# Full-row score matmuls, pair-wise stacks and a two-pass first projection in a two-layer transformer kernel

## The chip, the cores and the metric

The kernel runs on the eight cores of one Trainium2 chip. A core has five engines with instruction streams of their own: PE (TensorE, matrix products), DVE (VectorE), ACT (ScalarE), POOL (GpSimd) and SP (SyncE, which here only issues transfers). They wait for each other through semaphores. Core 2b and core 2b + 1 work on batch element b, each on one half of its 256 tokens; they share nothing while they run. The metric is the device time in microseconds of the slowest of the eight cores. TensorE's clock has two levels, 1.2 and 2.4 GHz; the profile gives the share that was granted.

## The reference

Two transformer layers on x (4 x 256 x 512), each an attention and a linear map with a residual and a layer norm behind each. Only the first attention matters here:

```python
q = (x @ Wq + bq)   # 32 heads of 16
k = (x @ Wk + bk)   # 8 key heads of 16, each shared by a group of 4 query heads
v = (x @ Wv + bv)
scores = einsum('bhqd,bhkd->bhqk', q, k) / sqrt(16)
scores = where(causal, scores, -1e9)
p = softmax(scores, axis=-1)
out = einsum('bhqk,bhkd->bhqd', p, v) @ Wo + bo
x = layernorm(x + out)
```

Then follow a linear map with dequantized weights, a second attention (32 heads of 128, 8 key heads, a distance-dependent bias) and a linear map with integer codes.

## The kernel before

Every product is made in three terms: an operand is split into a high part, rounded to the matmul's fp32r format, and a low part, the rest; high x high, high x low and low x high are added up in PSUM. ScalarE writes a high part (an ACTIVATE with Copy), DVE or POOL the low one (a subtraction).

**Start.** ScalarE's queue loads a first tile of the weights W0 and `first` (an identity and the biases), SP's queue two halves of the transposed x (`xt`), the other W0 tiles, `tables` and `wo`. W0 holds six tiles of 128 columns: k, q0 to q3, v. Column 16 g + d of a q tile is dimension d of group g's head. PE first does 11 `warm_up` products of 128x512 zeros (L1093), then projects tile by tile (`project0`, L1085): for each tile four chunks high x high (L1067), four low x high (L1075), four high x low (L1081), each with 256 columns, one per token. ScalarE reads a finished tile as its high part (L688), DVE makes the low part (L833) and a second copy of the high part (a cast, L835). The low parts of W0's first two tiles are DVE's, those of the last four POOL's (L618). So `terms[0..2]` hold, for all eight groups at their 16 partitions each, what a three-term product needs.

**Stacks.** SP waits until q3 has been read (L583), and then copies, in three transfers for each of eight groups (L588), 16 partitions each, the rows of a group below each other: high q, high q, low q against high k, low k, high k. A group's product then has 48 rows, and one matmul does all three terms. Behind the transfers of group 4 SP issues x, behind those of group 5 the biases, behind all of them `qv` and `qs` (the quantized linear weights), and then the first weight chunks of layer 2.

**Units.** The first attention is 16 units: eight groups for the core's own 128 queries over 256 keys (units 0 to 7), then for the context's 128 queries over 128 keys (8 to 15). The order of the groups is `GROUPS`; its first two are `UNSTACKED`: units 0 and 1 don't wait for stacks but take the three terms as matmuls of 16 rows straight from `terms` (L1118, 12 for a unit), all others use the stacks (`scores0`, L1102; L1121, four matmuls of 48 rows). A unit goes: scores on PE; minimum over the row with the mask on DVE (`unit_min`, L331); exp on ScalarE (L341); reciprocal on DVE (L348); norm on POOL (L358); transposes on PE (`unit_turn`, L391); high part on ScalarE (L399), low part on DVE (L403); value product on PE (`values0`, L1126; six matmuls of 512 columns for units of 256 keys, L1135, L1137, L1142). PE's order is written out by hand: scores of units 0, 1 and 2, then for unit n its first transposes, scores of unit n + 3, its other transposes, values of unit n - 1. Between these units stand pieces of other work at fixed places: parts of `wo`'s split on ScalarE and POOL, from unit 8 on the dequantization on DVE (L852), which reads `qv` and `qs`, from unit 10 on the projection behind the attention.

Every engine works through its list in order; an instruction that waits holds up all behind it.

Of the kernel before, what the change touches and what calls it, by code (L numbers as in the profile page):

```python
# [26 lines left out]
P = 128  # L27
# [36 lines left out]
GROUPS = (0, 2, 1, 3, 4, 5, 6, 7)  # L64
UNSTACKED = (0, 2)
# [21 lines left out]
WARM = 11  # L87
W0_DVE = 2
W0_LOADS = ((0,), (1,), (2, 3), (4, 5))
X_PARTS = 2  # L90
WF_AT = {8: 0, 9: 1, 10: 2, 11: 3}
# [28 lines left out]
def two_layers(nc, x_in, xt_in, first_in, w0_in, tables_in, qv_in, qs_in, wo0_in, bias_in, chunks_in, codes_in, out):  # L120
    root = ExitStack()
    with root:
# [10 lines left out]
        first = sb("first", [P, P + 6])  # L133
# [44 lines left out]
        W0raw = sb("W0raw", [P, 6, KC, P], F32, early_raw)  # L178
        W0h = sb("W0h", [P, 6, KC, P], F32R, early_raw)
        W0l = sb("W0l", [P, 6, KC, P], F32R, early_raw)  # L180
# [6 lines left out]
        terms = [sb(f"terms{r}", [P, GRP + 1, S], F32R, early_kv) for r in range(3)]  # L187
        stacked = sb("stacked", [P, NKV // 2, GRP + 1, S], F32R, early_kv)
        VTf = sb("VTf", [P, S], F32, early_kv)
# [13 lines left out]

        early_q = ExitStack()
# [8 lines left out]

        ident = first[:, 0:P]
# [37 lines left out]
        stack_loaded = [sem(f"stack_loaded{g}") for g in range(NKV)]  # L252
# [4 lines left out]
        a_full, a_hi, a_read, hi_copied = sem("a_full"), sem("a_hi"), sem("a_read"), sem("hi_copied")  # L257
# [307 lines left out]

        block = root.enter_context(nc.Block())

        @block.sync
        def _(sp):
            def load_w0(i):  # L570
                tiles = slice(W0_LOADS[i][0], W0_LOADS[i][-1] + 1)
                sp.dma_start(W0raw[:, tiles], w0_in[:, tiles]).then_inc(w0_loaded[i], 16)

            for i in range(X_PARTS):
                sp.dma_start(xt[:, xt_part(i)], xt_in[:, xt_part(i)]).then_inc(xt_loaded[i], 16)
            load_w0(1)
            load_w0(2)
            load_w0(3)
# [5 lines left out]
            sp.wait_ge(hi_copied, 1 + GRP)  # L584
            for g in sorted(GROUPS, key=UNSTACKED.count):
                for r in range(3):
                    row = 64 * (g % 2) + HD0 * r
                    sp.dma_start(stacked[row:row + HD0, g // 2].bitcast(F32),  # L588
                                 terms[r][HD0 * g:HD0 * (g + 1)].bitcast(F32)).then_inc(stack_loaded[g], 16)
                if g == 4:  # L590
                    sp.dma_start(X[:], x_in).then_inc(x_loaded, 16)
                if g == 5:
                    sp.dma_start(bias_b[:], bias_in.partition_broadcast(P)).then_inc(bias_loaded, 16)
# [18 lines left out]
        def _(pool):  # L612
# [3 lines left out]
            for m in range(W0_DVE, GRP + 2):  # L616
                hold(pool, w0_hi, m + 1)
                nc.gpsimd.tensor_tensor(W0l[:, m], W0raw[:, m], W0h[:, m].bitcast(F32),  # L618
                                        ALU.subtract).then_inc(w0_lo_pool, 1)
            unit_norm(pool, 0)  # L620
# [48 lines left out]
        def _(act):  # L669
# [8 lines left out]
            def w0_split(m):  # L678

                for i, tiles in enumerate(W0_LOADS):  # L680
                    if m == tiles[0]:
                        act.wait_ge(w0_loaded[i], 16)
                nc.scalar.activation(W0h[:, m], W0raw[:, m], ACT.Copy,
                                     scale=-SCALE0 if m == 0 else 1.0).then_inc(w0_hi, 1)

            def q_or_k(what, j, bias):
                bank = a_wait(what)
                nc.scalar.activation(terms[0][:, j, :], bank[:, 0:S], ACT.Identity, bias=bias).then_inc(a_hi, 1)  # L688
# [12 lines left out]
            for i in range(GRP):  # L701
                if i + 4 < 6:
                    w0_split(i + 4)
# [107 lines left out]
        def _(v):  # L811
# [31 lines left out]
            for m in range(1, W0_DVE):  # L843
                w0_split(m)
# [600 lines left out]
```

## Time and profile before

| | us |
|---|---|
| median of 3 runs (205.64 to 206.5) | 205.79 |
| profiled execution, its own time | 205.04 |
| its span, first to last instruction of the slowest core (core 0) | 203.2 |
| spans of the eight cores | 198.0 to 203.2 |
| PE busy | 184.6 (91%) |
| DVE busy | 156.6 (77%) |
| ScalarE busy | 138.8 (68%) |
| POOL busy | 105.3 (52%) |

A span is read off one execution; the time around it (1.84 us for this one) is start and end of the program. Times within the trace are counted from the span's start on the core named. The granted clock is a mean over a stretch: 0.50 means half clock throughout. A row of the timeline joins instructions of one line that follow each other, gives the time from the first's start to the last's end and, in brackets, how long the engine had been idle before and what ended it. "PEld" is the load of a stationary operand, which runs beside the products.

### The profile page before, as it was taken

To read this page: it belongs to the slowest core of one execution; us is meant where nothing else is said; L and a number is where in the kernel's file an instruction comes from. 1 tells how busy PE (TensorE), PEld (TensorE's weight loads), DVE (VectorE), ACT (ScalarE), POOL (GpSimd) and SP (SyncE) were. 2 spreads that over 40 slices of the span, in tenths; PEclk is the share of its full clock that TensorE was granted. 3 is DMA by queue.
4 is the path that set the end of the run, shared out by engine and by line. 5 is a ranking of instruction groups with operands and counts; after the bars stand their busy time and mean duration, and the time that the engine had idled before them with its cause. 6 is when DMAs were issued, how large, how long until landed. Compare 5 with 4: busy or idle time off the path is not lost. (4 is left out here: it accounts for less than half of the span.)

```text
span 203.2 us, 3250 instructions; the slowest of 8 cores (198.0 to 203.2 us)
## 1 busy us (share of the span) xinstructions
PE 184.6 (91%) x986; PEld 151.5 (75%) x986; DVE 156.6 (77%) x409; ACT 138.8 (68%) x367; POOL 105.3 (52%) x78
## 2 busy tenths in 40 slices
PE   7599799999999879699999899899999999997960
PEld 5499567787877658478789798788788878885840
DVE  0467775577878897976769966999998999897563
ACT  4374885699999866535485467997988798875200
POOL 8072476549737782463346032729585757636001
PEclk9979755599999999999999999999999999999997
DMA  6980799999960000627544650382958765000001
GB/s 152 249 296 16 88 227 206 199 284 295 313 218 2 3 3 0 205 87 202 203 166 185 213 205 0 73 332 61 313 177 287 213 203 181 27 2 0 5 0 52
DMA packets 5986, 30.19 MB, mean 149 GB/s; under 512 B 976, under 2 KB 1488, under 8 KB 3024
## 3 DMA queue, kind: packets, MB, share of 16 engines
q1 hardware_dynamic: 5536, 29.51, 48.6%
q10 hardware_dynamic: 432, 0.46, 0.8%
q8 instruction: 8, 0.13, 0.2%
q14 instruction: 10, 0.08, 0.1%
HBM read 27.74 MB, written 0.26 MB: 138 GB/s over the span
## 5 line engine op out<-in xcount | busy, mean ns | idle before, releaser
L358 POOL TENSOR_TENSOR scores_sb<-scores_sb,rowrec 128x1024 f32<-128x1024 f32 (+1 forms) x22 | 37.5, 1702 | 50.8 <-DVE rowrec L348 41.8
L341 ACT ACTIVATE scores_sb<-scores_sb,rowmin 128x256 f32<-128x256 f32 (+1 forms) x96 | 44.3, 464 | 8.3 <-DVE rowmin L331 7.6
L522 DVE TENSOR_TENSOR Wl<-raw,Wh 128x512 fp32r<-128x512 f32 x54 | 48.1, 920 | 0.0
L515 ACT ACTIVATE Wh<-raw 128x512 fp32r<-128x512 f32 x80 | 44.8, 627 | 1.9 <-PE bank L1157 1.7
L529 POOL TENSOR_TENSOR Wl<-raw,Wh 128x512 fp32r<-128x512 f32 x26 | 38.8, 1506 | 13.3 <-ACT Wh L515 13.3
L331 DVE CUSTOM_DVE_ANT_0 scores_sb<-bank,tables 128x256 f32<-128x256 f32 (+1 forms) x96 | 31.8, 374 | 12.9 <-issue 9.3
L399 ACT ACTIVATE PTh<-bank 128x512 fp32r<-128x512 f32 x40 | 22.9, 590 | 9.3 <-PE bank L391 9.2
L391 PE MATMUL bank<-first,scores_sb 128*128 128x128 f32 x160 | 26.1, 299 | 1.8 <-DVE scores_sb L364 1.2
L403 DVE TENSOR_TENSOR PTl<-bank,PTh 128x512 fp32r<-128x512 f32 x40 | 26.4, 677 | 0.5 <-ACT PTh L399 0.4
L391 PEld LDWEIGHTS bank<-first,scores_sb 128*128 128x128 f32 x160 | 20.2, 153 | 7.1 <-DVE scores_sb L364 1.9
L341 ACT ACTIVATION_READ_ACCUMULATOR scores_sb<-scores_sb,rowmin 128x1 f32 x96 | 18.2, 189 | 0.0
L435 POOL TENSOR_TENSOR rstd<-vareps,minus_half 128x1 f32<-128x1 f32 x5 | 3.7, 739 | 19.7 <-DVE vareps L1040 13.3
L1121 PE MATMUL bank<-stacked 48*128 48x256 f32 x56 | 12.2, 346 | 1.3 <-DMA stacked<-terms 1.2
L1050 PE MATMUL bank<-Wh,XTh 128*128 128x512 f32 x32 | 12.9, 404 | 0.0
L1051 PE MATMUL bank<-Wl,XTh 128*128 128x512 f32 x32 | 12.7, 396 | 0.0
L1052 PE MATMUL bank<-Wh,XTl 128*128 128x512 f32 x32 | 12.6, 394 | 0.0
L1121 PEld LDWEIGHTS bank<-stacked 48*128 48x128 f32 x56 | 9.0, 223 | 4.2 <-issue 2.3
L415 ACT ACTIVATE OTh<-bank 128x512 fp32r<-128x512 f32 x10 | 5.9, 594 | 9.0 <-PE bank L1302 8.2
L1135 PE MATMUL bank<-PTh,Vzh 128*128 128x512 f32 x24 | 11.7, 489 | 0.0
L1157 PE MATMUL bank<-Wh,OTh 128*128 128x512 f32 x40 | 11.6, 411 | 0.0
L1157 PE MATMUL bank<-Wl,OTh 128*128 128x512 f32 x40 | 11.1, 395 | 0.0
L1157 PE MATMUL bank<-Wh,OTl 128*128 128x512 f32 x40 | 11.0, 395 | 0.0
(131 smaller groups left out, 407.4 us busy)
## 6 DMA issues: line engine op xcount, KB each, us to landing
raw<-chunks_in SPq DMA_DIRECT2D x20, 1024.0 KB, 5.8
stacked<-terms SPq DMA_DIRECT2D x24, 80.0 KB, 3.7
W0raw<-w_in SPq DMA_DIRECT2D x2, 512.0 KB, 9.2
wo<-wo_in SPq DMA_DIRECT2D x1, 1024.0 KB, 12.7
qv<-q_vals_in SPq DMA_DIRECT2D x1, 1024.0 KB, 7.9
qs<-q_scales_in SPq DMA_DIRECT2D x1, 1024.0 KB, 10.6
scores_sb<-xt_in SPq DMA_DIRECT2D x2, 256.0 KB, 4.9
X<-x_in SPq DMA_DIRECT2D x1, 512.0 KB, 5.0
```

The source lines that it names most:

```text
L331: last = nc.vector.tensor_tensor_reduce(out=scores_sb[:, i, h, 0:w], in0=score_bank(n, half)[:, (h % 2) * S:(h % 2) * S + w], in1=table, s ...
L341: last = nc.scalar.activation(row, row, ACT.Exp, bias=rowmin[:, i, h:h + 1], scale=-1.0, accum_out=rowsum[:, i, h:h + 1])
L358: nc.gpsimd.tensor_tensor(view, view, scale, ALU.mult).then_inc(norm_done, 1)
L391: last = nc.tensor.transpose(turned_bank(p)[:, h * P:(h + 1) * P], scores_sb[:, n % SBUFS, h, part * P:(part + 1) * P], ident)
L399: nc.scalar.activation(PTh[:, p % PARTS, :], turned_bank(p)[:], ACT.Copy).then_inc(pt_hi, 1)
L403: nc.vector.tensor_tensor(PTl[:, p % PARTS, :], turned_bank(p)[:], PTh[:, p % PARTS, :].bitcast(F32), ALU.subtract).then_inc(pt_lo, 1)
L515: nc.scalar.activation(Wh[s][:, j, :], raw[(c - 2) % SLOTS][:, j, :], ACT.Copy).then_inc(w_hi, 1)
L522: nc.vector.tensor_tensor(Wl[s][:, j, :], raw[(c - 2) % SLOTS][:, j, :], Wh[s][:, j, :].bitcast(F32), ALU.subtract).then_inc(w_lo_dve, 1)
L529: nc.gpsimd.tensor_tensor(Wl[s][:, j, :], raw[(c - 2) % SLOTS][:, j, :], Wh[s][:, j, :].bitcast(F32), ALU.subtract).then_inc(w_lo_pool, 1)
L1050: nc.tensor.matmul(out_ap, lh, rh, start=start, stop=False)
L1121: last = nc.tensor.matmul(scores, stacked[rows, g // 2, h, t * P:(t + 1) * P], stacked[rows, g // 2, GRP, :], start=True, stop=True)
L1157: done = nc.tensor.matmul(out_ap, (xh, xh, xl)[kind][:, c, :], (wh, wl, wh)[kind][:, c, :], start=(first and i == 0), stop=(last and i == ...
```

## The change

It has four parts, all in the first layer's start.

- **Score matmuls over 128 rows.** Groups are now stacked in pairs: a pair's 32 partitions go to partitions 0 to 31 (high q, high k), 32 to 63 (high q, low k) and 64 to 95 (low q, high k) of its stack; 96 to 127 are zeros. To separate the two groups of a pair, k is stored twice, slot 0 with the odd group's rows multiplied by zero, slot 5 with the even one's (`parity`, two new columns of `first`). ScalarE makes the two masked high parts (`mask_k`), POOL the two low ones in one instruction. The stacks' rows 96 to 127 are set to zero by DVE for pairs 0 and 1, and POOL sets the whole stacks of pairs 2 and 3 to zero. Units 0 and 1 (now groups 0 and 1) use all 128 rows of `terms_hi` and `terms_lo` against `k_direct`, a k with all rows but one group's multiplied by zero: four tensor_scalar instructions on DVE (`direct_k`), for which unit 0 waits. The groups are taken in order 0 to 7.
- **Five transfers per pair** instead of six, 20 in all, in the order of pairs 1, 2, 3, 0, of 32 partitions each, with 6, 4, 2, 4 and 2 slots of 1 KB for each partition. SP waits for all masked parts and both memsets first. x follows pair 2, the biases pair 3. The casts that made a second copy of the high parts are gone.
- **First projections in two passes.** W0 and x lie in halves of the contraction: all six tiles over chunks 0 and 1 first, then all six over chunks 2 and 3. The loads come in that order, W0's in five transfers; its splits are eight pieces, five low parts on DVE, three on POOL. All of ScalarE's splits now precede its read of k. The term order within a tile is high x high, high x low, low x high.
- **Warm-up.** 13 products of zeros in place of 11 at the start, and two more behind the scores of unit 2, ahead of the first transposes.

```diff
-GROUPS = (0, 2, 1, 3, 4, 5, 6, 7)
-UNSTACKED = (0, 2)
+PAIRS = NKV // 2
+UNSTACKED = (0, 1)
+STACK_ORDER = (1, 2, 3, 0)
+TERM_DMAS = 5
-WARM = 11
-W0_DVE = 2
-W0_LOADS = ((0,), (1,), (2, 3), (4, 5))
+WARM = 13
+WARM_RAMP = 2
+W0_LOADS = ((0, (0, 1)), (0, (2, 3)), (0, (4, 5)), (1, (0, 1)), (1, (2, 3, 4, 5)))
+W0_PIECES = ((0, (0,)), (0, (1,)), (0, (2, 3)), (0, (4, 5)), (1, (0,)), (1, (1,)), (1, (2, 3)), (1, (4, 5)))
+W0_DVE = (0, 1, 2, 4, 5)
+W0_POOL = (3, 6, 7)
...
             sp.wait_ge(a_read, a_use("q3") + 1)
-            sp.wait_ge(hi_copied, 1 + GRP)
-            for g in sorted(GROUPS, key=UNSTACKED.count):
-                for r in range(3):
-                    row = 64 * (g % 2) + HD0 * r
-                    sp.dma_start(stacked[row:row + HD0, g // 2].bitcast(F32),
-                                 terms[r][HD0 * g:HD0 * (g + 1)].bitcast(F32)).then_inc(stack_loaded[g], 16)
+            sp.wait_ge(k_hi_masked, 2)
+            sp.wait_ge(k_lo_masked, 1)
+            sp.wait_ge(stack_zeroed, 2)
+            def stack(i, block, slots, terms):
+                sp.dma_start(stacked[32 * block:32 * (block + 1), i, slots].bitcast(F32),
+                             terms[32 * i:32 * (i + 1), slots].bitcast(F32)).then_inc(stack_loaded[i], 16)
+            for i in STACK_ORDER:
+                stack(i, 0, slice(0, GRP + 2), terms_hi)
+                stack(i, 1, QS, terms_hi)
+                stack(i, 1, KS, terms_lo)
+                stack(i, 2, QS, terms_lo)
+                stack(i, 2, KS, terms_hi)
...
POOL:
+            nc.gpsimd.memset(stacked[:, PAIRS // 2:].bitcast(F32), 0.0).then_inc(stack_zeroed, 1)
+            for i in W0_POOL:
...
+            hold(pool, a_read, a_use("k") + 1)
+            nc.gpsimd.tensor_tensor(terms_lo[:, KS], k_lo.bitcast(F32).unsqueeze(1).broadcast_to([P, 2, S]),
+                                    parity.unsqueeze(2).broadcast_to([P, 2, S]), ALU.mult).then_inc(k_lo_masked, 1)
...
ScalarE:
             x_split(0)
-            w0_split(0)
+            for i in range(4):
+                w0_split(i)
             x_split(1)
...
+            for i in range(4, 8):
+                w0_split(i)
...
             for i in range(GRP):
-                if i + 4 < 6:
-                    w0_split(i + 4)
-                q_or_k(f"q{i}", i, first[:, P + i:P + i + 1])
+                q_or_k(f"q{i}", terms_hi[:, 1 + i], first[:, P + i:P + i + 1])
+                if i < 2:
+                    mask_k(i)
...
DVE:
-                nc.vector.tensor_copy(terms[again][:, j, :], terms[0][:, j, :].bitcast(F32)).then_inc(hi_copied, 1)
+            def direct_k(j, r):
+                if r == 1:
+                    v.wait_ge(a_read, a_use("k") + 1)
+                nc.vector.tensor_scalar(k_direct[j][:, r], (k_hi, k_lo)[r].bitcast(F32), one_group[j], None,
+                                        ALU.mult).then_inc(direct_ready, 1)
+            nc.vector.memset(stacked[96:P, 0:PAIRS // 2].bitcast(F32), 0.0).then_inc(stack_zeroed, 1)
...
-            q_or_k("k", GRP, bk_s[:], 2, 1)
+            q_or_k("k", k_hi, k_lo, bk_s[:])
+            direct_k(0, 0)
+            direct_k(1, 0)
             for i in range(GRP):
-                q_or_k(f"q{i}", i, first[:, P + i:P + i + 1], 1, 2)
+                q_or_k(f"q{i}", terms_hi[:, 1 + i], terms_lo[:, 1 + i], first[:, P + i:P + i + 1])
+                if i < 2:
+                    direct_k(i, 1)
...
PE:
-            project0("k", 0)
-            for i in range(GRP):
-                project0(f"q{i}", i + 1)
-            project0("v", GRP + 1)
+            for part in range(X_PARTS):
+                project0("k", 0, part)
+                for i in range(GRP):
+                    project0(f"q{i}", i + 1, part)
+                project0("v", GRP + 1, part)
...
                         if direct:
-                            for i, (q, k) in enumerate(((0, 0), (0, 1), (2, 0))):
-                                last = nc.tensor.matmul(scores, terms[q][own_rows, h, t * P:(t + 1) * P],
-                                                        terms[k][own_rows, GRP, :], start=(i == 0), stop=(i == 2))
-                            continue
-                        last = nc.tensor.matmul(scores,
-                                                stacked[rows, g // 2, h, t * P:(t + 1) * P],
-                                                stacked[rows, g // 2, GRP, :], start=True, stop=True)
+                            last = three(scores, terms_hi[:, 1 + h, cols], terms_lo[:, 1 + h, cols], k_direct[g][:, 0],
+                                         k_direct[g][:, 1], True, True)
+                        else:
+                            last = nc.tensor.matmul(scores, stacked[:, g // 2, 1 + h, cols],
+                                                    stacked[:, g // 2, (g % 2) * (GRP + 1)], start=True, stop=True)
...
             scores0(1)
             scores0(2)
+            warm_up(WARM_RAMP)
             for n in range(FIRST1):
```

`GRP` is 4, `QS` slots 1 to 4 (the heads' q), `KS` slots 0 and 5 (the two masked k); `three` issues the three terms.

## Rows read from the trace of the kernel before

**Rows 1.** Page: granted clock in 40 slices, tenths; then one window of PE, core 0.

```profile
PEclk9979755599999999999999999999999999999997
...
24.00:40.00 16.00, 15.47 (x52) 0.50 0.97 195
```

**Rows 2.** View of all cores: span and mean granted clock.

```profile
core 0: 203.2 us, clock 0.943
...
core 3: 198.0 us, clock 0.968
core 4: 202.8 us, clock 0.952
```

**Rows 3.** Timeline of PE, core 0: start us, us, engine, line, operation, count, idle before.

```profile
18.92 1.68 PE L1118 MATMUL bank<-terms 16*128 16x256 f32 x12
...
23.77 1.22 PE L1121 MATMUL bank<-stacked 48*128 48x256 f32 x4 [1.17 <-DMA stacked<-terms]
...
35.52 1.22 PE L1121 MATMUL bank<-stacked 48*128 48x256 f32 x4
...
40.70 0.73 PE L1121 MATMUL bank<-stacked 48*128 48x256 f32 x4
...
43.78 0.74 PE L1121 MATMUL bank<-stacked 48*128 48x256 f32 x4
```

**Rows 4.** Timeline of PE on core 3, then on core 4: anchors T and S.

```profile
16.75 1.69 PE L1118 MATMUL bank<-terms 16*128 16x256 f32 x12
...
35.55 0.73 PE L1121 MATMUL bank<-stacked 48*128 48x256 f32 x4
...
21.43 1.68 PE L1118 MATMUL bank<-terms 16*128 16x256 f32 x12
...
40.35 0.73 PE L1121 MATMUL bank<-stacked 48*128 48x256 f32 x4
```

**Rows 5.** Windows of PE, core 3: stretch, us, busy us (count), granted clock, DMA share, GB/s.

```profile
6.00:7.00 1.00, 0.17 (x2) 1.00 0.93 292
21.00:22.00 1.00, 0.84 (x4) 0.70 0.82 92
```

**Rows 6.** Timeline of PE and ScalarE, core 0, then ScalarE, core 4: projections and splits.

```profile
18.36 0.63 PE L1081 MATMUL bank<-XTl,W0h 128*128 128x256 f32 x4
...
10.76 1.15 ACT L683 ACTIVATE W0h<-W0raw 128x512 fp32r<-128x512 f32 x2 [1.04 <-DMA W0raw<-w_in]
...
12.46 0.63 ACT L683 ACTIVATE W0h<-W0raw 128x512 fp32r<-128x512 f32 x1 [0.19 <-DMA W0raw<-w_in]
...
13.54 0.62 ACT L683 ACTIVATE W0h<-W0raw 128x512 fp32r<-128x512 f32 x1
```

**Rows 7.** Timeline of POOL, core 0: norms of units 0 and 1.

```profile
23.28 1.89 POOL L358 TENSOR_TENSOR scores_sb<-scores_sb,rowrec 128x1024 f32<-128x1024 f32 x1 [6.61 <-DVE rowrec L348]
...
26.41 1.89 POOL L358 TENSOR_TENSOR scores_sb<-scores_sb,rowrec 128x1024 f32<-128x1024 f32 x1
```

**Rows 8.** Transfers: SP timeline, core 0; landing times of the stacks; an issue of the page.

```profile
18.90 6.52 SPq L588 DMA_DIRECT2D stacked<-terms  x9
...
DMA to landing us min/median/max: 2.7/3.7/5.4
...
qs<-q_scales_in SPq DMA_DIRECT2D x1, 1024.0 KB, 10.6
```

**Rows 9.** Timeline of DVE, core 0: first reader of qv and qs.

```profile
57.15 0.69 DVE L852 SCALAR_TENSOR_TENSOR qv<-qv,qs 128x512 f32<-128x512 int32 x1
```

**Rows 10.** Timeline of DVE, then POOL, core 0: memsets, low parts, casts, splits.

```profile
L835 DVE CAST terms<-terms x5: 278/983/1410, 12.8 to 18.5; 128x256 fp32r<-128x256 f32 x5
...
18.12 0.48 DVE L833 SCALAR_TENSOR_TENSOR terms<-bank,first,terms 128x256 fp32r<-128x256 f32 x1 [0.71 <-ACT terms L688]
...
0.74 2.02 POOL L613 MEMSET Vzh<- 128x2304 f32 x1 [0.29 <-POOLq L1425]
...
11.54 5.13 POOL L618 TENSOR_TENSOR W0l<-W0raw,W0h 128x512 fp32r<-128x512 f32 x4 [6.80 <-ACT W0h L683]
```

More of the change, by code:

```diff
@@ L690, in _, with w0_split @@
-            act.dma_start(W0raw[:, 0:1], w0_in[:, 0:1]).then_inc(w0_loaded[0], 16)
+            def w0_split(i):
+                part, tiles = w0_piece(i)
+                for j, (load_part, load_tiles) in enumerate(W0_LOADS):
+                    if part == load_part and tiles.start == load_tiles[0]:
+                        act.wait_ge(w0_loaded[j], 16)
+                nc.scalar.activation(W0h[:, part, tiles], W0raw[:, part, tiles], ACT.Copy,
+                                     scale=-SCALE0 if tiles.start == 0 else 1.0).then_inc(w0_hi, 1)
@@ L847, in wf_split @@
+            w0_split(5)
             def wf_split(i):
@@ L1085, in project0, with wait_w0_lo, wait_w0_hi @@
-            def project0(what, m):
-                bank = a_bank(what)
-                hi_hi(bank, m)
-                lo_hi(bank, m)
-                hi_lo(bank, m)
+            def wait_w0_lo(part, m):
+                i = [part == p and m in tiles for p, tiles in W0_PIECES].index(True)
+                if i in W0_DVE:
+                    pe.wait_ge(w0_lo, W0_DVE.index(i) + 1)
+                else:
+                    pe.wait_ge(w0_lo_pool, W0_POOL.index(i) + 1)
+            def wait_w0_hi(part, m):
+                pe.wait_ge(w0_hi, [part == p and m in tiles for p, tiles in W0_PIECES].index(True) + 1)
@@ new lines, in project0 @@
+            def project0(what, m, part):
+                bank = banks[A_BANK[a_use(what)]]
+                pe.wait_ge(x_hi, part + 1)
+                wait_w0_hi(part, m)
+                for c in range(HC):
+                    nc.tensor.matmul(bank[:, 0:S], W0h[:, part, m, c, :], XTh[:, part * HC + c, :],
+                                     start=(part == 0 and c == 0), stop=False)
+                pe.wait_ge(x_lo, part + 1)
+                for c in range(HC):
+                    nc.tensor.matmul(bank[:, 0:S], W0h[:, part, m, c, :], XTl[:, part * HC + c, :],
+                                     start=False, stop=False)
+                wait_w0_lo(part, m)
+                for c in range(HC):
+                    last = nc.tensor.matmul(bank[:, 0:S], W0l[:, part, m, c, :], XTh[:, part * HC + c, :],
+                                            start=False, stop=(part == X_PARTS - 1 and c == HC - 1))
+                if part == X_PARTS - 1:
+                    last.then_inc(a_full, 1)
```

148 lines of the change are left out of this document (71 added, 77 removed).

## The prediction

> **What bounds the kernel now.** I began with the page's clock row: TensorE's granted clock sinks from about 25 to 40 us and is full nearly everywhere else [rows 1]. Then the view of all cores: their spans differ by 5 us, and the core with the lowest mean clock is the slowest, the one with the highest the fastest [rows 2]. To see where they part I read the timeline of PE on several cores and took three anchors: T, where the first score matmuls of unit 0 start (L1118); S, where those of unit 6 start (the fifth group of L1121 that a unit issues); and the end. Core 0 has T 18.92, S 40.70, end 203.2; core 3 has 16.75, 35.55, 198.0; core 4 has 21.43, 40.35, 202.8 [rows 2, 3, 4]. From S to the end it is 162.5, 162.45 and 162.45 us, and the other five cores give 162.4 to 162.5 as well. So the span is T + D + 162.45, with D = S - T, and nothing behind S makes a core slow or fast. T + D is 40.7 on core 0, 40.35 on core 4, 35.55 on core 3.
>
> D is 18.8 us on core 3 and 18.9 on core 4, but 21.8 on core 0. All of it hangs on the clock. A unit whose PE work is at full clock takes 3.08 us (40.70 to 43.78); at half clock, which lasted here until 40, it took 5.2 us (35.52 to 40.70), and four score matmuls 1.22 instead of 0.74 us [rows 3]. The clock fell near the first stacked scores on each core and came back before 35.55 on core 3 and only near 40 on core 0. What let it fall: on core 3 PE idled 0.83 of the microsecond from 6 on, between 128-row matmuls, and the clock stayed at 1.00; in the one from 21 on, after four microseconds of matmuls of 16 rows, it was down to 0.70 although PE was busy for 0.84 of it [rows 5]. And from 24 to 40 core 0's PE is busy for 15.47 of 16 us [rows 1]: it alternates transposes, 48-row score matmuls and (from unit 0's values on) 128-row ones, and the clock stays at half. So thin matmuls and transposes seem to hold no clock; full-row ones do.
>
> **The change, part by part.** (1) Rows. Twenty-four direct score matmuls of 16 rows and 56 stacked ones of 48 become 128-row ones. They have the same 256 columns: 12 of 16 rows take 1.68 us, 4 of 48 rows 0.74 [rows 3], 4 of 128 rows 0.63 [rows 6]. So the edit costs PE nothing (bounds 0 to -0.1 us for each four), and its gain is the clock alone.
>
> (2) D at full clock. Unit 0 is turned at T + 6.3, when POOL has normalized it (23.28 + 1.89 = 25.17, T + 6.25); POOL then does its split and the norm of unit 1, which ends at T + 9.4 (26.41 + 1.89 - 18.92) [rows 7]. From there PE's 3.08 us per unit rule: units 1 and 2 bring PE to T + 15.55, and scores of unit 6 follow the first transposes, 0.53 on: D = 16.1. That is 2.7 us below cores 3 and 4, 5.7 below core 0.
>
> (3) Stacks. Before, unit 2's scores waited for 3 transfers, issued from 18.90 on at 0.72 us each (9 in 6.52), and started at T + 4.85. Now they wait for a pair's 5: 5 x 0.6 to 0.72 = 3.0 to 3.6 us, plus a landing of 2.7 to 5.4 [rows 8], so T + 5.7 to T + 9. I take T + 6.2: today the third issue ends at 18.90 + 3 x 0.72 = 21.1 and the scores start 2.65 later, and 3.6 + 2.65 = 6.2. The direct matmuls end at T + 3.6, so PE idles 2.6 us where it idled 1.17: this may let the clock fall on some cores even so. Behind the wait stand scores of unit 2 (0.5), two warm-up matmuls (0.45 at full clock, 0.85 at half) and the first turn, at T + 7.3 in place of 6.3; POOL's chain to T + 9.4 hides nearly all of it. Pair 2 (10 transfers) lands at T + 6.5 + 3.7 = 10.2 where unit 4's scores come at T + 9.9; pair 3, behind X, at T + 10.4 + 3.7 to 5.4 = 14.1 to 15.8, before S at 16.1. Tight, worth 0.3 us; if a pair lands 2 us late, those 2 us are on the path. What stands behind them in SP's queue (qv, qs) goes out near T + 14.5, after 22 transfers instead of 26, and lands 8 to 10.6 later [rows 8], near 45, ahead of its first reader, which comes at 57.15 today [rows 9] and some 4 us earlier then.
> For the clock I add 0.8 us: it falls on some cores in that gap, and scores, warm-ups and scores again (all 128 rows) bring it back, mostly under POOL's chain; 0.8 is a third of the 2.7 that cores 3 and 4 lose. D = 16.1 + 0.3 + 0.8 = 17.2; bounds 16.1 and 21.8.
>
> (4) Projections and T. The two passes need half the loads before PE has work for all six tiles; 13 warm-ups instead of 11 (some 0.4 us each) end at about 7, and shorten the pause behind which the clock fell here (the 7 at 10 to 15 us [rows 1]). The total of loads is the same, so the last one, L, lands as now: by 12.46 on core 0 (where ScalarE waited for it) and by 13.54 at the latest on core 4 [rows 6]; I take 13.4. Behind it, now, stand two splits of ScalarE (1.15 for two), then the read of k (0.5, as DVE's of the same size): L + 1.6, then k's low part on DVE (0.48): L + 2.1. POOL splits the two last pieces, 1.28 each (5.13 for four), from L + 0.6 to L + 3.2, and then masks k's low part (1.3) to L + 4.5. With PE behind POOL, q3 is full at L + 3.5. DVE's list is k, two masked copies of it, q0, one, q1, one, q2, q3. The five casts of this size took 0.28 at least, 0.98 in the middle and 1.41 at most, from 12.8 to 18.5, and POOL was at its four splits from 11.54 to 16.67 [rows 10]: beside POOL they last up to the end of one of its instructions. So the first two end at L + 3.3 and L + 4.6, and the other six (0.4, 0.3, 0.4, 0.3, 0.4, 0.4) at L + 6.8. With no such blocking, q3's own path gives L + 4.7. I take L + 6.7, as the casts are the nearest rows: T = 19.2 on core 0 (0.3 later than now), 20.1 on core 4 (1.3 earlier). The five casts go, but the masked copies take their place on DVE. ScalarE's two masks of k (about 0.4 each, as its reads) lie between q reads that wait for PE or DVE. PE idles from the end of v, near L + 4.3, to T; if the clock falls in that pause, the direct matmuls run at half clock, some 0.7 us on the way to unit 0, hidden by the wait for the stack.
> The Trainium skill's page "SBUF — State Buffer", section "Who interferes with whom", says that VectorE's two-port copies, casts and tensor_scalar operations and a GpSimd instruction exclude each other for a whole instruction. It speaks against this change, which puts four tensor_scalar operations beside POOL's last splits; by it T is L + 6.7, without it L + 4.7. The casts agree with it: 0.98 to 1.41 us beside POOL, 0.28 without.
>
> (5) Memsets. Both new ones are of 3072 columns, 2.7 us each by POOL's of 2304 in 2.02. DVE's begins behind its first, at about 1.4, and ends near 4.1 with nothing yet to split; POOL's takes part of the 6.8 us in which POOL idled ahead of its first split [rows 10]. I count 0, at most 0.5 where loads come early.
>
> **Sum.** Slowest is core 4: 20.1 + 17.2 + 162.45 = 199.75 us of span against 203.2. The profiled execution took 205.04, 1.84 more than its span: 201.6. The median of the runs is 205.79, 0.75 above that execution: 202.3.
>
> **Rivals.** (a) Everything holds: T = L + 4.7 = 18.1 and D = 16.1 give 196.65, so 199.2 us. For it: core 3's clock outlived a pause of 0.8 us [rows 5]; against: the casts, and the 2.6 us gap.
> (b) The clock falls in the new gap on a slow core and comes back only with the first block of value matmuls, as on cores 3 and 4 today: D = 18.9 + 0.4, so 20.1 + 19.3 + 162.45 = 201.85, thus 204.4 us. For it: that is what most cores do now, and two warm-ups are short; against: the score matmuls now count too.
> (c) Slower. The stacks are the bound: 576 KB per pair replace 480, in pieces of 32 rows. If they land at the worst row (5.4) and each pair loses 1.5 us more, PE pauses before units 2, 4 and 6, the clock stays at half as on core 0 now: D = 21.8 + 1.5; 20.1 + 23.3 + 162.45 = 205.85, so 208.4. It passes today's 40.7 of T + D from D = 20.6 on core 4 on. For it: the DMA engines are busy at 0.97 from 24 to 40 [rows 1]; against: PE waited for stacks only once, 1.17 us.
> (d) The change does not do what it says: row count does not hold the clock, D stays at up to 21.8 on a core of T 19.2 and 18.9 on one of 20.1: 203.45, so 206.0, no change. Against it stand [rows 5].
>
> **Chances.** Forecast 0.45 (its own range 200.9 to 203.6), (a) 0.15, (b) 0.22, (c) 0.12, (d) 0.06. A measurement here can tell 0.5% (1.0 us) from nothing. Of (b) two thirds count as faster, of (d) most as no change: faster 0.74, same 0.13, slower 0.13. The range reaches from (a) to just below (d): 199.3 to 205.8.
>
> **What would show it.** In the changed kernel: granted clock 1.00 or cold for under 5 us between 20 and 40; PE waiting for DMA about 2.5 us ahead of the first stacked scores; unit 6's scores near 37 on core 4 and 162.4 us to the end from there; DVE's masked copies of over 1 us beside POOL, and T from 19 to 20. It is wrong if the clock is at 0.50 past 32 on a slow core, if PE waits for later pairs, or if the time behind S moves from 162.4 by over 1 us.

## The result, and the profile after

The changed kernel takes 200.06 us (median of 4 runs, 199.62 to 200.75) against 205.71 us (4 runs, 204.92 to 206.5) for the one before: a ratio of 0.973, 95% interval 0.968 to 0.978. A second series gave 0.976 (0.972 to 0.980). In some executions of every kernel the cores of one die run at a lower clock; the ratios leave them out. The forecast was 202.3, with 199.3 to 205.8 as its range: right in sign, 2.2 us too slow. Against the kernel before, 3.5 us of gain were forecast and 5.65 came.

The profiled execution took 200.75 us, its span was 198.9 us, on core 5. The page's clock row and the view of all cores answer [rows 1] and [rows 2]:

```profile
PEclk9999699999999789999999999999999999999998
```

```profile
core 0: 197.8 us, clock 0.979
...
core 2: 198.4 us, clock 0.972
core 3: 195.0 us, clock 0.989
core 4: 196.7 us, clock 0.979
core 5: 198.9 us, clock 0.979
```

The dip of the clock from 10 to 40 us has shrunk to one slice, and there is a new one, at 65 to 75 us.

The span is cut as in the prediction: T is the start of unit 0's scores, D the time from there to unit 6's scores, the rest runs from those to the end (us):

| | T | D | rest | at half clock, 8 to 48 us | span |
|---|---|---|---|---|---|
| before, mean of 8 cores | 19.35 | 19.63 | 162.48 | 10.2 to 20.5 | 201.45 |
| after, mean of 8 cores | 19.09 | 16.69 | 161.19 | 0 to 6.8 | 196.96 |
| after, the cores | 17.73 to 20.20 | 15.67 to 17.35 | 160.65 to 161.30, core 5 162.63 | | 195.0 to 198.9 |

"At half clock" is 2 x (1 - granted clock), summed over windows of 1 us: the time spent at the lower level. Of 4.49 us of mean gain D brings 2.94, the rest 1.29 and T 0.26.

The timeline of PE on core 2, the slowest core but for core 5, has no row for T with its count (each matmul is one row; the first of unit 0 starts at 20.20); what follows answers [rows 3, 4]:

```profile
25.45 0.74 PE L1168 MATMUL bank<-stacked 128*128 128x256 f32 x4 [1.91 <-DMA stacked<-terms_hi]
26.02 0.63 PE L1140 MATMUL bank<-OTh 128*128 128x512 f32 x2
26.52 0.75 PE L407 MATMUL bank<-first,scores_sb 128*128 128x128 f32 x4
26.93 1.20 PE L1168 MATMUL bank<-stacked 128*128 128x256 f32 x4
...
30.51 1.20 PE L1168 MATMUL bank<-stacked 128*128 128x256 f32 x4
...
34.76 0.72 PE L1168 MATMUL bank<-stacked 128*128 128x256 f32 x4
...
37.50 0.72 PE L1168 MATMUL bank<-stacked 128*128 128x256 f32 x4
```

Unit 2's scores wait 1.91 us for their stack and start at T + 5.25. Behind that pause the clock falls (1.20 us for four at 26.93 and 30.51) and is back before 34.76. Unit 6's scores start at 37.50, so D is 17.30 here. Core 3, whose clock did not fall here, has 15.67.

### The profile page after: what moved, and what is told of

Its sections match the earlier page's. It is cut to its first block and busy times, and to the rows that moved or that the text cites. A ratio compares the mean times of both kernels' runs of the same rounds, so it can differ in the third digit from the quotient of the medians.

```text
span 198.9 us, 3276 instructions; the slowest of 8 cores (195.0 to 198.9 us)
## 1 busy us (share of the span) xinstructions
PE 177.3 (89%) x990; PEld 147.7 (74%) x990; DVE 160.7 (81%) x412; ACT 138.8 (70%) x371; POOL 107.4 (54%) x79
## 5 line engine op out<-in xcount | busy, mean ns | idle before, releaser
L357 ACT ACTIVATE scores_sb<-scores_sb,rowmin 128x256 f32<-128x256 f32 (+1 forms) x96 | 44.9, 475 | 9.6 <-DVE rowmin L347 9.4
L407 PE MATMUL bank<-first,scores_sb 128*128 128x128 f32 x160 | 23.6, 279 | 3.4 <-POOL scores_sb L374 1.9
L407 PEld LDWEIGHTS bank<-first,scores_sb 128*128 128x128 f32 x160 | 18.5, 143 | 8.2 <-POOL scores_sb L374 3.2
L357 ACT ACTIVATION_READ_ACCUMULATOR scores_sb<-scores_sb,rowmin 128x1 f32 x96 | 19.2, 200 | 0.0
L436 DVE TENSOR_TENSOR OTl<-bank,OTh 128x512 fp32r<-128x512 f32 x10 | 6.9, 689 | 6.3 <-ACT OTh L431 6.2
L1106 PE MATMUL bank<-KTh,QTh 128*128 128x256 f32 x32 | 9.5, 298 | 1.5 <-DVE KTl L517 0.8
L1168 PE MATMUL bank<-stacked 128*128 128x256 f32 x56 | 10.1, 302 | 0.8 <-DMA stacked<-terms_hi 0.8
```

The costliest lines, as they stand in the source:

```text
L357: last = nc.scalar.activation(row, row, ACT.Exp, bias=rowmin[:, i, h:h + 1], scale=-1.0, accum_out=rowsum[:, i, h:h + 1])
L407: last = nc.tensor.transpose(turned_bank(p)[:, h * P:(h + 1) * P], scores_sb[:, n % SBUFS, h, part * P:(part + 1) * P], ident)
L1106: nc.tensor.matmul(out_ap, lh, rh, start=start, stop=False)
```

## The step that failed: time behind unit 6's scores

The prediction took the time from unit 6's scores to the end over unchanged, at 162.45 us, and counted the change of rows as free. On seven of eight cores it is 160.65 to 161.30 us, 160.98 in the mean, not 162.45. It goes between the units: from unit 6's scores to unit 15's it took 27.0 us before and takes 24.9 to 25.4 now; units 6 and 7 take 2.86 to 2.94 us each (mean of the two), in place of 3.08. The timeline of PE on core 3 before the change, then after it, both at full clock, around the same unit's scores (transposes, scores, first two value products):

```profile
55.11 0.60 PE L391 MATMUL bank<-first,scores_sb 128*128 128x128 f32 x4
55.63 0.73 PE L1121 MATMUL bank<-stacked 48*128 48x256 f32 x4
56.29 0.50 PE L1135 MATMUL bank<-PTh,Vzh 128*128 128x512 f32 x1
56.63 0.39 PE L1137 MATMUL bank<-PTh,Vzl 128*128 128x512 f32 x1
```

```profile
52.20 0.60 PE L407 MATMUL bank<-first,scores_sb 128*128 128x128 f32 x4
52.55 0.72 PE L1168 MATMUL bank<-stacked 128*128 128x256 f32 x4
53.11 0.39 PE L1181 MATMUL bank<-PTh,Vzh 128*128 128x512 f32 x1
53.33 0.40 PE L1183 MATMUL bank<-PTh,Vzl 128*128 128x512 f32 x1
```

The four scores last as long as ever; that is what [rows 3] and [rows 6] had been read for. But they start 0.35 us behind the start of the transposes, where it was 0.52, the first value product starts 0.56 behind the scores, where it was 0.66, and the second 0.22 behind the first, where it was 0.34. That is 0.39 us in all, and this unit takes 1.61 us in place of 2.00. The groups of weight loads say what stands between, first before the change (36 to 60 us, core 3), then after it; the columns behind the bar are busy time, mean ns, idle time ahead:

```profile
L1121 PEld LDWEIGHTS bank<-stacked 48*128 48x128 f32 x33 | 4.4, 185 | 1.3 <-issue 1.3
```

```profile
L1168 PEld LDWEIGHTS bank<-stacked 128*128 128x128 f32 x36 | 4.8, 190 | 0.0
```

1.3 us over 33 loads, in groups of four, are 0.16 us ahead of each group, in which the load of the first stationary operand waited for nothing that the profile shows. Nine units make 1.4 us of it. On the way out the load of the first full-row operand behind the scores started 0.13 us after the one before had ended; now, where nothing else holds it up, it follows at once. So the switch costs on both sides of the short products. In units 6 to 9 the second part has no full effect: on core 3 the transposes behind the scores now start 0.72 us after them (0.67 before), and what they wait for the profile does not show; on other cores units of 2.75 and 2.97 us alternate. Three of the later units gain 0.4 us each, and one, in which PE waits for DVE, loses 0.2.

Some 0.3 us is lost again at the very end of the program. From unit 15's scores to the end it took 135.5 us before and takes 135.7 after, although the last matmul comes 0.1 us earlier: from its start to the end it is 6.13 us on core 3 before and 6.46 after, and the last output lands 0.40 us ahead of the end before, 0.72 after.

## Experiments

**Rows of the stacked score matmuls.** Four kernels, each the changed one with a shorter stack in the product. With 96 rows nothing is left out (96 to 127 are zeros); 64 rows leave out low q x high k, 48 also half of high q x low k (the odd group's), 32 leave only high x high.

```diff
-  last = nc.tensor.matmul(scores, stacked[:, g // 2, 1 + h, cols],
-                          stacked[:, g // 2, (g % 2) * (GRP + 1)], start=True, stop=True)
+  last = nc.tensor.matmul(scores, stacked[0:96, g // 2, 1 + h, cols],
+                          stacked[0:96, g // 2, (g % 2) * (GRP + 1)], start=True, stop=True)
```

96 rows: 

> The changed kernel, its 56 stacked matmuls over rows 0 to 95 (the zero rows 96 to 127 left out; same result). Theory 1 (a matmul that covers fewer than all rows starts about 0.15 us late behind full-row transposes, which is what the full rows took out of each unit: 3.08 to 2.93 us): a unit at full clock takes 3.08 us again, S to the end 162.4 instead of 161.0, so about 201.5 us; the clock stays as in the changed kernel. Rival (the row count of the scores has nothing to do with the 0.15 us; it came with another part of the change): 2.93 us, 200.1 us.

48 rows: 

> The changed kernel, its 56 stacked matmuls over rows 0 to 47 only; the third term and half of the second are left out of the scores. Theory 1 (full rows in the scores bring the clock back earlier): on the cores where the clock falls it stays at half until the values of unit 0 or 1, as before the change; D rises from 16.2 to 17.4 to some 18 to 21 on most cores, units take 3.08 us, 203.5 us. Rival (the earlier return of the clock is the work of the two warm-up matmuls and of the full-row direct matmuls): D as in the changed kernel, only the slower unit, 201.5 us.

64 rows: 

> The changed kernel with the stacked score matmuls on rows 0 to 63 of the stack (high x high and high x low; the term low q x high k is left out). It tells apart why 48 rows gave 3.07 us per unit and 96 and 128 rows 2.86 to 2.93. Theory 1 (48 cuts a 32-row block in two, whole blocks are free): 2.86 to 2.93 us per unit at full clock, units 6 to 15 in 24.9 to 25.4 us. Rival (the fewer rows, the dearer the switch from 128-row transposes): 3.0 to 3.1 us per unit, 26.5 to 27 us for units 6 to 15. On the clock, both: cold for a time between that of 96 rows (0 to 7 us) and of 48 rows (0 to 17 us).

32 rows: 

> The changed kernel with the stacked score matmuls on rows 0 to 31 alone (high x high; the other two terms are left out). Theory 1 (whole 32-row blocks are free): 2.86 to 2.93 us per unit at full clock. Rival (fewer rows are dearer): 3.05 us or more. If 64 rows are fast and 32 slow, the count decides and not the block. On the clock both expect the long cold time of 48 rows or more (up to 17 us), D over 18 on most cores.

| rows | time, us | ratio | units 6 and 7, mean | unit 6 to 15 | rest | D | half clock |
|---|---|---|---|---|---|---|---|
| 128 | 200.06 | 0.973 (0.968 to 0.978) | 2.86 to 2.94 | 24.9 to 25.4 | 160.7 to 161.3 | 15.7 to 17.3 | 0 to 6.8 |
| 96 | 199.91 | 0.976 (0.971 to 0.982) | 2.85 to 2.93 | 24.9 to 25.4 | 160.6 to 161.2 | 15.9 to 17.4 | 3.4 to 6.8 |
| 64 | 206.71 (one run) | none | 3.07 to 3.08 | 27.0 | 162.7 to 162.8 | 16.4 to 21.6 | 3.4 to 13.7 |
| 48 | 206.28 | 1.006 (1.002 to 1.010) | 3.07 | 27.0 | 162.7 to 162.9 | 16.1 to 23.0 | 0 to 17.1 |
| 32 | 205.49 (one run) | none | 3.08 | 27.0 | 162.7 to 163.0 | 16.4 to 20.1 | 0 to 10.2 |

("Rest" leaves out the cores whose clock falls again near 66 us, see below: one with 96 rows, one with 64, two each with 48 and 32.) Two things part between 64 and 96 rows. First the switch from full rows to the scores and back: 0.15 us a unit at units 6 and 7, up to 0.4 later, about 1.7 us in all. The weight loads with 64 rows (core 3), then with 96 (core 0), both from 38 to 60 us:

```profile
L1168 PEld LDWEIGHTS bank<-stacked 64*128 64x128 f32 x29 | 3.9, 185 | 1.3 <-issue 1.3
```

```profile
L1168 PEld LDWEIGHTS bank<-stacked 96*128 96x128 f32 x31 | 4.2, 190 | 0.0
```

That 96 rows are spared too falls to a theory by which all 128 must be used; that 64 and 32 pay what 48 pay falls to the one by which whole blocks of 32 rows are free. The limit lies between 64 and 96 rows (65 to 95 were not tried), when products with all 128 rows stand around it. How far down the stack the rows reach is not what decides: in the kernel before, the odd groups lay on rows 64 to 111, 48 rows again, and their scores started 0.53 us behind the transposes like those of the even groups on rows 0 to 47. The Trainium skill's page "TensorE: Matmul & The Clock Gate", section "Part 3: Packing small matmuls — row/col tiling", says that a weight load overlaps matmuls in flight only when the row groups differ. By that no full-row load should run beside a full-row product. Here it does: in the changed kernel, on core 3, the load of a full-row score operand starts at 36.77 us, while four full-row transposes run from 36.45 to 37.05, and it is the shorter operands, 32 to 64 rows, whose load waits 0.16 us more. The measurement decides.

Second, the clock. The windows of PE from 28 us on, with 48 rows, core 3:

```profile
28.00:32.00 4.00, 3.61 (x15) 0.50 1.01 249
32.00:36.00 4.00, 4.00 (x14) 0.50 1.05 245
36.00:40.00 4.00, 4.00 (x15) 0.50 1.00 354
```

PE is busy for 11.61 of 12 us and stays at half clock, although a good part of this is value products of 128 rows. Over the three kernels with 64 rows or fewer, half clock lasted longer than 6.8 us on 14 of 24 cores, up to 17.1 us; over the two with 128 and 96 on none of 16. It was not forced: on three of the 24 it never fell. So the products' rows decide less whether the clock falls than how soon it comes back. Whether it is the rows themselves, or the idle steps at each switch that come with them, no run tells: both part at the same place, between 64 and 96 rows. With 48 rows the whole gain of the change is gone (1.006). That includes the two-pass start and the pair-wise stacks, which were left in.

**Rows of the direct score matmuls.** Units 0 and 1 on rows 0 to 31 alone; the result is the same, as only groups 0 and 1 are taken there.

```diff
-  last = three(scores, terms_hi[:, 1 + h, cols], terms_lo[:, 1 + h, cols], k_direct[g][:, 0],
-               k_direct[g][:, 1], True, True)
+  last = three(scores, terms_hi[0:32, 1 + h, cols], terms_lo[0:32, 1 + h, cols], k_direct[g][0:32, 0],
+               k_direct[g][0:32, 1], True, True)
```

> The changed kernel, its 24 direct matmuls of units 0 and 1 over rows 0 to 31 (the others hold zeros for these groups; same result). Theory (thin matmuls let the clock fall): it falls ahead of the first stacked scores on nearly every core, not on about half, D 17.3 on all, 0.5 to 1 us more than 200.1: 200.8. Rival (the pauses on both sides decide, not the rows): 200.1 us and the same share of cores.

Only the profiled execution, 199.69 us, can be compared with the others, so there is no ratio. In it the clock falls at 18.7 to 21.5 us on all eight cores and is low for 6.8 us (core 6: 10.2), where with 128 rows the fall comes at 19 to 27 us on six cores and lasts 3.4 or 6.8 (in a second profile of the changed kernel on all eight, 3.4 us each). But D is 16.7 to 17.5, against 15.7 to 17.3: a good part of the early fall lies in the wait for the stack. The rows of the direct matmuls lengthen the time at half clock and are worth little time; those of the stacked ones carry the gain.

**The two products behind unit 2.**

```diff
-            warm_up(WARM_RAMP)
```

> The changed kernel without its two warm-up matmuls behind the scores of unit 2. Theory (full-row scores bring the clock back): D changes by under 0.5 us, 200.1 to 200.6. Rival (the two warm-ups do it): the clock comes back with the values only, D 18 to 19 on the cores where it fell, 202 us.

Measured 200.45 us, 0.979 (0.975 to 0.984); D 15.9 to 17.5 us, in the mean 16.5 against 16.7 with them. No gain from them shows. (Two of its cores had the late fall described below.)

**Parts of the change alone, on the kernel before.** No part of the computation is left out in them. First the warm-up (13 in place of 11, and two behind unit 2's scores):

```diff
-WARM = 11
+WARM = 13
...
             scores0(2)
+            warm_up(2)
```

> The kernel before with the warm-ups of the changed one alone (13 at the start, two behind the scores of unit 2). Theory (rows hold the clock): it still falls and comes back only with the values; 205.2 to 205.8 us. Rival (warm-ups are the gain): D falls to about 17, 203 us.

204.2 us, 0.998 (0.995 to 1.001): nothing. D stays at 18.7 to 20.0 us. Then the two-pass start alone, with its loads and splits, stacks and score matmuls as before:

```diff
-            project0("k", 0)
-            for i in range(GRP):
-                project0(f"q{i}", i + 1)
-            project0("v", GRP + 1)
+            for part in range(X_PARTS):
+                project0("k", 0, part)
+                for i in range(GRP):
+                    project0(f"q{i}", i + 1, part)
+                project0("v", GRP + 1, part)
```

> The kernel before with the two-pass first projections, their loads and splits alone; scores, stacks and casts as before. Theory (the change's masked copies of k delay T, the two passes bring it forward): T is 1 to 2 us earlier than in the changed kernel, about L + 5.5 as the five casts still meet POOL, 17 to 19 on the cores; D 18.8 to 21.8 as before; 204 us. Rival (the two passes bring nothing): T as before, 205.7 us.

203.72 us, 0.996 (0.993 to 0.999). T is earlier (16.4 to 18.6 us), D as long as before (19.5 to 20.0), the rest 162.4 to 162.6 on seven cores. It is worth 0.4% of the 2.7%. T comes 5.7 us behind the landing of the last W0 load there, on seven of eight cores, and 6.64 in the changed kernel, whose masked copies stand in place of the casts and cost about 1 us.

**The masked copies on DVE.** L is, as in the prediction, the landing of the last W0 load, at which the first of ScalarE's last two splits starts. In the changed kernel T stands 6.64 us behind it on every core: 19.76 behind 13.13 on core 5. (Two expectations, that of the two-pass start above and that of the control below, count from the start of the very last split, 0.54 us later.) The timeline of DVE and of POOL there:

```profile
14.77 0.48 DVE L877 SCALAR_TENSOR_TENSOR XB<-bank,bk_s,XB 128x256 fp32r<-128x256 f32 x1 [2.47 <-ACT XB L726]
15.18 1.40 DVE L883 TENSOR_SCALAR X1h<-XB,first 128x256 fp32r<-128x256 f32 x1
16.49 1.12 DVE L883 TENSOR_SCALAR X1l<-XB,first 128x256 fp32r<-128x256 f32 x1
17.54 0.47 DVE L877 SCALAR_TENSOR_TENSOR terms_lo<-bank,first,terms_hi 128x256 fp32r<-128x256 f32 x1
17.93 0.34 DVE L883 TENSOR_SCALAR X1h<-XB,first 128x256 fp32r<-128x256 f32 x1
...
13.90 2.52 POOL L652 TENSOR_TENSOR W0l<-W0raw,W0h 128x512 fp32r<-128x512 f32 x2 [2.99 <-ACT W0h L721]
16.38 1.08 POOL L656 TENSOR_TENSOR terms_lo<-XB,first 128x512 fp32r<-128x512 f32 x1
```

(`k_direct` lies in X1h and X1l.) The first two masked copies take 1.40 and 1.12 us and end with POOL's instructions (16.58 beside 16.42, 17.61 beside 17.46, by start plus duration); alone the same copy takes 0.34. v1 moves the two high copies to ScalarE and the two low ones behind q3:

```diff
ScalarE:
                 if i < 2:
                     mask_k(i)
+                    nc.scalar.activation(k_direct[i][:, 0], k_hi.bitcast(F32), ACT.Copy,
+                                         scale=one_group[i]).then_inc(direct_ready, 1)
DVE:
-            direct_k(0, 0)
-            direct_k(1, 0)
             for i in range(GRP):
                 q_or_k(f"q{i}", terms_hi[:, 1 + i], terms_lo[:, 1 + i], first[:, P + i:P + i + 1])
-                if i < 2:
-                    direct_k(i, 1)
+            direct_k(0, 1)
+            direct_k(1, 1)
```

> The changed kernel, with the two masked copies of k's high part on ScalarE and those of the low part on DVE behind q3's, when POOL has ended its mask. Theory (DVE's copies blocked by POOL are what T waits for): DVE's list ends about 1.3 us earlier, T from 17.7 to 20.2 down to 16.5 to 18.9, 198.8 us. Rival (T waits for the loads and PE): T and the time stay, 200.1 us.

199.2 us, 0.9735 (0.970 to 0.977). By the ratio that can't be told from the changed kernel (0.973 and 0.976); what moved is read from the traces. The timeline of DVE on core 5, L = 12.51:

```profile
16.82 0.88 DVE L879 SCALAR_TENSOR_TENSOR terms_lo<-bank,first,terms_hi 128x256 fp32r<-128x256 f32 x2 [0.67 <-ACT terms_hi L726]
17.61 0.34 DVE L885 TENSOR_SCALAR X1h<-XB,first 128x256 fp32r<-128x256 f32 x1
17.87 0.35 DVE L885 TENSOR_SCALAR X1l<-XB,first 128x256 fp32r<-128x256 f32 x1
```

q3's low part ends at L + 5.2 in place of L + 6.6, and T is L + 5.86 on all eight cores. The stack's transfers, which wait for q3, go out 1.4 us earlier, and unit 2's scores start at T + 4.1. On six cores the clock does not fall. On five of them D is 15.5: now POOL's chain of norms sets it (on core 0 the first transposes of units 0 and 1 wait for it, 0.95 and 1.52 us). On the sixth (core 3) D is 16.95, as unit 6's scores wait 1.21 us for the last pair. v2 adds an earlier issue of the first pair's two key transfers (ahead of SP's wait for q3).

```diff
+            stack(STACK_ORDER[0], 1, KS, terms_lo)
+            stack(STACK_ORDER[0], 2, KS, terms_hi)
             sp.wait_ge(a_read, a_use("q3") + 1)
```

> The kernel v1 with the first pair's two transfers of keys issued as soon as k is masked, ahead of q3. Theory (the wait for the first stack lets the clock fall): PE waits 1 us less ahead of unit 2's scores, the clock falls on fewer cores; 0.5 us under v1, 198.3 us. Rival (POOL's chain to unit 1 hides the wait): as v1.

198.7 us, 0.972 (0.968 to 0.976), which can't be told from v1. Unit 2's scores come at T + 4.0 and D stays at 15.5, since PE would only wait for POOL instead. (On one core of v2, and on two of v3 below, T came 6.6 to 6.7 us behind L all the same; the cause is open.)

**The second dip of the clock.** Core 5 of the changed kernel is slow by its time behind unit 6's scores, 162.63 us. Its PE from 65.9 us on, by timeline, then by windows (stretch, us, busy us and count, granted clock, DMA share, GB/s):

```profile
65.94 0.62 PE L1223 MATMUL bank<-first,X 128*128 128x128 f32 x4
67.78 1.11 PE L407 MATMUL bank<-first,scores_sb 128*128 128x128 f32 x4 [1.22 <-DVE scores_sb L380]
68.55 2.06 PE L1203 MATMUL bank<-Wh,X1h 128*128 128x512 f32 x4
```

```profile
66.00:68.00 2.00, 0.78 (x6) 0.88 0.00 0
68.00:70.00 2.00, 2.00 (x8) 0.50 0.03 8
70.00:72.00 2.00, 2.00 (x8) 0.76 0.00 0
```

PE waits 1.22 us for DVE's norm of unit 15, comes back at half clock and stays there until about 71. The seven other cores have the same pause (1.21 to 1.22 us) and no fall, and before the change all eight had it, and none fell. The changed kernel was run again, beside a version with three idle products in that pause (v2 with, ahead of unit 15's transposes):

```diff
+                if n == FIRST1 - 1:
+                    pe.wait_ge(scores_read, 2 * (FIRST1 - 2) + 1)
+                    for _ in range(3):
+                        nc.tensor.matmul(banks[0][:], terms_hi[:, 1, 0:P], terms_hi[:, 1:3].rearrange("p a s -> p (a s)"), start=True, stop=True)
                 unit_turn(pe, n, 0)
```

> The changed kernel once more, as a control beside v3 on one chip. Both theories: ratio to before near 0.974 (0.970 to 0.978), T at L + 6.07 on all eight cores (L is the start of ScalarE's last W0 split), unit 2's scores at T + 5.1 to 5.7, time behind S 160.7 to 161.3 us except on cores whose clock falls near 65 to 68, where it is 162.3 to 162.8. Theory 1 (the pause of 1.2 us ahead of unit 15's transposes lets the clock fall on some cores, on which ones being chance) expects one to four such cores, others than core 5. Theory 2 (it is a property of core 5) expects core 5 alone.

> v2 (hi masked k copies on ScalarE, first pair's keys issued before q3) plus three products of 128x512 whose results are not used, on PE in the pause of 1.2 us ahead of unit 15's transposes. Theory 1 (the idle time itself lets the clock fall near 66): no core shows a granted clock under 0.9 between 60 and 72 us, the time behind S is 160.6 to 161.3 on all eight cores instead of up to 162.6, and the median falls by 0.5 to 1.3 us under v2's 198.7, to about 197.8. Rival (the fall comes from what PE does there, transposes and few matmuls from 60 on, not from the last pause): one to four cores still have 162.3 or more behind S, and the median stays at 198.4 to 198.9. Cost if the three products outlast the pause: at most 0.2 us.

The control gave 200.2 us, 0.976 (0.972 to 0.980). Now core 2 had the fall (windows of 2 us from 66 on: 0.86, 0.50, 0.79) and 162.48 us behind unit 6's scores, the seven others 160.9 to 161.0. So it is no property of core 5. In this profile the earlier fall, between 19 and 27 us, came on all eight cores, for 3.4 us each, with D at 16.0 to 16.95. The late fall came on three cores of v1 and four of v2, and the kernel before with the two-pass start alone had one (core 1: 0.50 from 70 to 72 us behind the pause, 164.17 us behind unit 6's scores). So it doesn't come with the rows either: the pause was there all along, and which cores it meets differs from one execution to the next. (Another pause 2.9 us ahead of it grew from 0.63 to 0.82 us with 96 and 128 rows; but the fall came with 0.63 as well.) v3, timeline of PE on core 3:

```profile
64.12 0.63 PE L1226 MATMUL bank<-first,X 128*128 128x128 f32 x4
64.50 0.95 PE L1253 MATMUL bank<-terms_hi 128*128 128x512 f32 x3
65.97 0.66 PE L407 MATMUL bank<-first,scores_sb 128*128 128x128 f32 x4 [0.52 <-DVE scores_sb L380]
```

The pause is 0.52 us, the clock is 1.00 from 56 to 74 us on all eight cores, and the time behind unit 6's scores is 160.8 to 161.3 on all of them. v3 takes 198.05 us, 0.966 (0.962 to 0.970), the fastest kernel of this study: 2.15 us under the changed kernel on the same chip, with intervals that don't meet. That is the gain of the three edits together (v1, v2 and the fill). What the fill adds to v2 (0.972, 0.968 to 0.976, on another chip) is within the noise, and that the fill keeps the clock rests on one profile; the kernel before, without it, had no late fall on any core either.

## Why the prediction was right or wrong

- **The account in T, D and rest** held: it adds up on every core, and what moved can be read off each term.
- **The forecast as a sum.** 20.1 + 17.2 + 162.45 was meant for the slowest core, core 4. Core 2 has 20.20 + 17.30 + 160.86. T fits for the reasons given; D fits by luck as well, since two errors cancel in it (its floor too high, the price of the fall too low, see below). The main line's own range was 200.9 to 203.6, and 200.06 lies below it, nearer to rival (a), 199.2, whose T did not come and whose D came on some cores alone.
- **D** was forecast as 17.2 on the slow core, and is 17.30 on core 2; on all cores 15.67 to 17.35. The clock came back as forecast, before 35 us, with score matmuls over 128 rows, and with 48 it did not on three cores [the rows experiment]. That had been argued from [rows 5] and [rows 1] alone. The price of the fall was too small: 0.8 was counted, and core 2, with 6.8 us at half clock, has 1.6 more than core 3, which has none.
- **The floor of D**, 16.1, was 0.6 too high: 15.50 where nothing falls (v1). It contains the failed term twice: two units at 2.80 and 2.96 for 3.08 give 0.4, scores 0.36 for 0.53 behind the transposes 0.2.
- **The stacks** come at T + 5.15 to T + 5.71, forecast T + 6.2 (bounds 5.7 to 9). PE's pause was forecast as 2.6 us and is 1.8 to 2.4 on six cores, 0.80 and 1.00 on cores 5 and 6, whose direct matmuls ran at half clock in part. The first transposes, forecast at T + 7.3, came at T + 6.3 on three cores and at up to T + 7.29 (core 5) on the others. One later pair was late: on core 0 unit 6's scores waited 0.41 us, forecast as "tight, worth 0.3". It stands in the timeline of PE there:

```profile
36.14 0.60 PE L407 MATMUL bank<-first,scores_sb 128*128 128x128 f32 x4
37.15 0.74 PE L1168 MATMUL bank<-stacked 128*128 128x256 f32 x4 [0.41 <-DMA stacked<-terms_hi]
```

- **T** was forecast as L + 6.7 and is L + 6.64 on all eight cores, step by step: POOL's last splits run from L + 0.77 to 3.3 (forecast 0.6 to 3.2), its mask ends at L + 4.35 (4.5), the two slow copies at L + 3.45 and L + 4.5 (3.3 and 4.6). Read from [rows 10] as copies that last to the end of POOL's instruction, they did just that. L was 13.56 on core 2, forecast 13.4 for the slowest. The rival (a) had T at L + 4.7 without the blocking; v1, whose slow copies are gone, has q3's low part ready at L + 5.2 and T at L + 5.86, as two masked copies still stand behind it.
- **The time behind S** is the step that failed. "So the edit costs PE nothing (bounds 0 to -0.1 us for each four)" was read from the durations of rows; the gain lay in their starts, -0.17 us ahead of each four and up to -0.2 behind them, -1.2 to -1.8 us in all. The prediction had read the distance itself, scores "0.53 on" behind the first transposes, and took it over into the changed kernel as a constant. Its own sign of being wrong, a time behind S that moves from 162.4 by over 1 us, was met.
- **From span to median** lies the other part of the 2.2 us. The time around the span is 1.85 us (forecast 1.84). But the 0.75 us by which the median stood above the profiled execution did not carry over: here the median is 0.69 below it, since the profiled execution had the late fall on its slowest core. The other three executions' slowest cores had spans of 197.8 to 198.3 us; against the forecast's 199.75 that is the term behind S again.
- **The memsets** cost nothing that shows: POOL idled 2.99 us ahead of its last two splits.
- **The rivals**: (b), clock back only with the values, and (c), stacks as the bound, would have needed D of 19.3 and 23.3; no core had over 17.35. The fewer rows of the experiment bring (b) and (d) about (D up to 23.0). Of (a)'s two conditions, no blocking of DVE and a clock that survives the gap, one was met on two of eight cores here, and on none in the second profile. The forecast's sign "cold for under 5 us" failed on cores 1 and 2 (6.8).

What stays open: on what it hangs whether a core's clock survives the pause at 66 us, what the transposes behind the scores wait for in units 6 to 9, and why the program's end takes 0.3 us more (it does with 48 rows as well, 162.75 against 162.45, and not with the warm-up or the two-pass start alone, so it comes with a part of the change that neither has).

## What to carry to other kernels

Judge a shorter or longer contraction by the distance between the starts of neighbouring groups and by the idle time ahead of the weight loads, not by the matmuls' durations: here 48 rows among full-row products cost 0.17 us on the way in and up to 0.2 on the way out, and 128 rows none, at equal durations. Products padded with zeros to full rows can pay twice, in the switch and in the clock, at the price of a few more bytes to stack. And when a copy is put on DVE, look what POOL does in that moment; ScalarE took the same copies in 0.50 us each with nothing in their way.

## What the runs showed of the hardware beyond what was expected

- A stationary operand of 32, 48 or 64 rows behind full-row transposes starts its load 0.16 us late, and the next full-row one follows 0.13 us late; with 96 or 128 rows neither has to.
- TensorE at half clock stayed there from 28 to 40 us while it was busy for 11.61 of 12 us, in a mixture of transposes, 48-row products and 128-row value products; with 96 or 128 rows in place of the 48 half clock lasted 6.8 us at most on 63 of 64 cores in eight profiles, 10.2 on the last (core 6 with the 32-row direct products).
- Behind the same pause of 1.2 us near 66 us the clock falls on none to four of eight cores, on other ones from execution to execution, and each of these cores takes about 1.5 us longer. With 0.95 us of products without use in the pause it fell on none of eight, in one profile.
